# Causal attention and a ternary FFN on eight cores: first FFN tokens in four transposed pieces, token buffers moved, residual loads on GpSimd's queue

## The diff under test

Three things. `F_xq` and the tap buffers change places: `F_xq` now lies on `UT`, one buffer on each, and `F_hs`, `F_y` lie on `WvT`. The tokens of chunk 0 are no longer loaded by one transposing DMA after the attention steps, but by four of 128 rows each (`first_tokens`), behind the weight tiles of steps 27 to 30 in SyncE's program, and wait for the scores of block 27 instead of the last value product; their row maxima are loaded behind the fourth. The residual input `x` is loaded from GpSimd's queue, behind the stores of the same step, and no longer from SyncE's; with that SyncE also drops its wait for the value weights `WvT` ahead of the first FFN weights. GpSimd waits for the last value product, instead of the last scores, before it starts on the FFN.

```diff
-    foff = RU
+    foff = RWV          # F_hs, F_y, F_z0, F_Mx
...
-    foff = RWV
+    foff = RU
     F_xq = [F_(f"F_xq{i}", [128, ECH, 512], BF16) for i in range(2)]
...
     def sync_program(sp):
-        def load_x(g):
-            if g >= 2:
-                sp.wait_ge(xln_stored[g % 2], 16 * (g // 2))
-                sp.wait_ge(xqm_done, g - 1)
-            b, t = divmod(g, NT)
-            sp.dma_start(out=XS[g % 2][:], in_=x_d[b, t * 128:(t + 1) * 128, :]
-                         ).then_inc(xs_in[g % 2], 16)
...
-        sp.wait_ge(wv_in, 16 * ECH)
-        load_x(0)
-        load_x(1)
-        for I in range(NR):
-            for k in range(4):
-                load_weights(4 * I + k)
-            if I >= 2:
-                load_x(I)
...
+        def first_tokens(k):
+            sp.wait_ge(s_mm, NR - 4)
+            sp.wait_ge(xq_stored[k % 2], 16 * (k // 2 + 1))
+            sp.wait_ge(xq_stored[(k + 1) % 2], 16 * ((k + 1) // 2 + 1))
+            sp.dma_start_transpose(out=F_xq[0][:, :, 128 * k:128 * k + 128],
+                                   in_=s_xq[128 * k + 1:128 * k + 129, :]
+                                   ).then_inc(xq_in[0], 16)
+            if k == 3:
+                sp.wait_ge(m1_stored, 16)
+                sp.dma_start(out=F_m1[0][:], in_=s_m1[1:513].partition_broadcast(128)
+                             ).then_inc(m1_in[0], 16)
...
         def load_tokens(c):
-            if c == 0:
-                sp.wait_ge(v_mm, 2 * NR)
-            if c >= 2:
+            if c == 1:
+                sp.wait_ge(s_mm, NR)
+            else:
                 sp.wait_ge(w1_mm, HCH * (c - 1))
                 sp.wait_ge(hs_done, HCH * (c - 1))
...
+        for I in range(NR):
+            for k in range(4):
+                load_weights(4 * I + k)
+            if I >= NR - 5 and I < NR - 1:
+                first_tokens(I - NR + 5)
...
-        load_tokens(0)
         load_tokens(1)
...
     def tensor_program(pe):     # w1_group
-                pe.wait_ge(xq_in[c % 2], 16 * (c // 2 + 1))
+                pe.wait_ge(xq_in[c % 2], 16 * (c // 2 + 1) + (0 if c % 2 else 48))
...
     def gpsimd_program(pool):   # behind the loads of WvT
+        def load_x(g):
+            if g >= 2:
+                pool.wait_ge(xln_stored[g % 2], 16 * (g // 2))
+                pool.wait_ge(xqm_done, g - 1)
+            b, t = divmod(g, NT)
+            pool.dma_start(out=XS[g % 2][:], in_=x_d[b, t * 128:(t + 1) * 128, :]
+                         ).then_inc(xs_in[g % 2], 16)
+
+        load_x(0)
+        load_x(1)
...
             if I >= 3:
                 store_xq(I - 3)
+            if 2 <= I < NR:
+                load_x(I)
...
-        pool.wait_ge(s_mm, NR)
+        pool.wait_ge(v_mm, 2 * NR)
         pool.wait_ge(h0_done, 1)
```

More of the change, by code:

```diff
@@ L170, in build_program @@
     F_Mx = F_("F_Mx", [128, 512], BF16)
-    assert foff <= RG
+    assert foff <= RS
     foff = RG
@@ L347, in sync_program @@
                      ).then_inc(bvb_in, 16)
-        sp.wait_ge(wv_in, 16 * ECH)
-        load_x(0)
-        load_x(1)
-        for I in range(NR):
-            for k in range(4):
-                load_weights(4 * I + k)
-            if I >= 2:
-                load_x(I)
[L356 to L360, removed]
+        def first_tokens(k):
[6 more added lines that the diff above has]
+            if k == 3:
                 sp.wait_ge(m1_stored, 16)
-                sp.dma_start(out=m10[:], in_=s_m1[0:1].partition_broadcast(128)
-                             ).then_inc(m10_in, 16)
+                sp.dma_start(out=F_m1[0][:], in_=s_m1[1:513].partition_broadcast(128)
+                             ).then_inc(m1_in[0], 16)
         def load_tokens(c):
@@ L382, in load_tokens @@
                          ).then_inc(m1_in[par], 16)
+        for I in range(NR):
[3 more added lines that the diff above has]
+                first_tokens(I - NR + 5)
+            if I == NT:
+                sp.wait_ge(xq_stored[0], 16)
+                sp.dma_start_transpose(out=xq0[:], in_=s_xq[0:16, :]
+                                       ).then_inc(xq0_in, 16)
+            if I == NT + 11:
+                sp.wait_ge(m1_stored, 16)
+                sp.dma_start(out=m10[:], in_=s_m1[0:1].partition_broadcast(128)
+                             ).then_inc(m10_in, 16)
         def load_residual(j):
```

## What the kernel has to compute

```python
# x: (16, 2048, 1024) float32
def attn(X):
    q = X @ Wq.T + bq;  k = X @ Wk.T + bk;  v = X @ Wv.T + bv
    scores = q @ k.T / sqrt(1024)             # masked where j > i
    return softmax(scores, axis=-2) @ v       # softmax over the rows i
def bit_linear(x, w):                         # x in 8 bits per row, w in {-1, 0, 1}
    return act_quant(x) @ weight_quant(w).T
def ffn(x):                                   # w1: 1024 -> 4096, w2: 4096 -> 1024
    h = bit_linear(x, w1)
    h = silu(depthwise_conv1d(h, conv_w, conv_b))   # three taps along the sequence
    return bit_linear(h, w2)
x = layernorm(x + attn(x))
x = layernorm(x + ffn(x))
```

## The kernel as it stood

| | |
|---|---|
| time, median of 3 runs | 1513.97 us (1512.34 to 1516.25) |
| the profiled execution | 1517.45 us |
| span of its slowest core (core 5) | 1515.8 us |
| spans of all cores | 1500.9 to 1515.8 us |
| mean granted TensorE clock, core 5 | 0.975 |
| TensorE busy | 1427.3 us (94%) |
| VectorE busy | 1156.2 us (76%) |
| ScalarE busy | 956.8 us (63%) |
| GpSimd busy | 650.8 us (43%) |

### Profiler output for the unedited kernel

One profiled execution on the slowest core, in us unless ns is written; L12 is line 12 of the kernel. 1 busy time (PEld: TensorE's weight loads), 2 busy tenths in 40 slices (PEclk: granted clock), 3 DMA queues, 4 the chain that ended last, 5 costly groups with the idle time before them and its releaser, 6 DMA issues.

```text
span 1515.8 us, 28818 instructions; the slowest of 8 cores (1500.9 to 1515.8 us)
## 1 busy us (share of the span) xinstructions
PE 1427.3 (94%) x7162; PEld 652.8 (43%) x7162; DVE 1156.2 (76%) x2083; ACT 956.8 (63%) x1428; POOL 650.8 (43%) x1068
## 2 busy tenths in 40 slices
PE   6899999999999967769999999999999999999996
PEld 2444444444444523224444444444444444444442
DVE  1047767738877757889898898899899898898853
ACT  0125444426666537877777777777777777777642
POOL 6001112101112217876665565566656565555311
PEclk9899999999999889999999999999999999999998
DMA  9966888837777792010021021021031030010111
GB/s 124 168 189 212 240 272 267 266 130 238 257 245 265 268 198 84 1 36 1 29 63 57 29 70 50 29 77 43 29 84 37 29 91 29 29 56 29 56 70 42
DMA packets 83524, 170.27 MB, mean 112 GB/s; under 512 B 39024, under 2 KB 41360, under 8 KB 83360
## 3 DMA queue, kind: packets, MB, share of 16 engines
q1 hardware_dynamic: 66912, 128.57, 27.0%
q0 software_dynamic: 16448, 39.87, 11.2%
HBM read 132.72 MB, written 41.96 MB: 115 GB/s over the span
## 4 chain that ended last, share of the span: by engine, by line
PE 75%; DMA 8%; DVE 6%; issue 5%; ACT 3%; POOL 1%; SPq 1%; DVEq 0%; ACTq 0%; POOLq 0%
PE scores L630 28%; PE bank L596 24%; PE scores L459 6%; PE bank L435 5%; PE bank L484 5%; PE bank L423 5%; DMA STA<-w1t 3%; DMA STA<-w2t 2%; DVE F_y L883 2%; ACT F_g L1134 2%; DMA WqB<-wq 1%; DMA F_xq<-s_xq 1%; DVE misc L774 1%; DMA s_xln<-XS 1%; PE bank L615 1%
## 5 line engine op out<-in xcount | busy, mean ns | idle before, releaser
L596 PE MATMUL bank<-F_xq,W1q 128*128 128x512 bf16 (+1 forms) x2048 | 488.5, 383 | 30.6 <-DVE F_hs L874 19.2
L630 PE MATMUL scores<-W2q,F_g 128*128 128x512 fp8e4 x2048 | 477.6, 379 | 4.9 <-ACT F_g L1143 4.9
L1283 POOL TENSOR_TENSOR F_y<-F_y,F_z 128x512 f32<-128x512 f32 (+1 forms) x256 | 349.0, 1363 | 253.2 <-ACT F_z L1122 253.2
L596 PEld LDWEIGHTS bank<-F_xq,W1q 128*128 128x128 fp8e4 x2048 | 199.6, 99 | 285.2 <-issue 57.3
L630 PEld LDWEIGHTS scores<-W2q,F_g 128*128 128x128 bf16 x2048 | 200.0, 98 | 247.9 <-issue 7.8
L1114 ACT ACTIVATE F_y<-F_hs,cols 128x512 f32<-128x512 f32 x256 | 184.4, 720 | 162.7 <-DVE F_hs L874 148.4
L874 DVE TENSOR_TENSOR F_hs<-bank,F_m 128x512 f32<-128x512 f32 (+1 forms) x256 | 175.2, 684 | 74.4 <-PE bank L596 61.5
L1134 ACT ACTIVATE F_g<-F_y,cols 128x512 bf16<-128x512 f32 x256 | 184.0, 719 | 35.5 <-DVE F_y L883 34.1
L883 DVE SCALAR_TENSOR_TENSOR F_y<-F_hs,cols,F_y 128x512 f32<-128x512 f32 (+1 forms) x256 | 191.4, 748 | 1.6 <-POOL F_y L1283 1.6
L958 DVE TENSOR_TENSOR F_u<-F_g,F_sbc 128x512 int8<-128x512 bf16 x256 | 188.5, 741 | 2.1 <-ACT F_sbc L1150 2.1
L1143 ACT CAST F_g<-F_u 128x512 bf16<-128x512 int8 x256 | 154.6, 604 | 45.4 <-DVE F_u L958 45.0
(11 more groups left out here) (126 smaller groups left out, 1350.5 us busy)
## 6 DMA issues: line engine op xcount, KB each, us to landing
STA<-w1t SPq DMA_DIRECT2D x64, 512.0 KB, 6.4
STA<-w2t SPq DMA_DIRECT2D x48, 512.0 KB, 7.2
XS<-x SPq DMA_DIRECT2D x32, 512.0 KB, 4.5
s_xln<-XS POOLq DMA_DIRECT2D x32, 512.0 KB, 5.6
F_xt<-s_xln SPq DMA_DIRECT2D x32, 512.0 KB, 3.3
out<-F_xt SPq DMA_DIRECT2D x32, 512.0 KB, 2.7
XT<-xt POOLq DMA_DIRECT2D x32, 256.0 KB, 16.4
s_xq<-XQ POOLq DMA_DIRECT2D x32, 256.0 KB, 5.5
```

The source lines that it names most:

```text
L596: mm = pe.matmul(out=B[4 + (n + 2) % 3][:, 0:w], lhsT=W1q[:, e8, s * 128:(s + 1) * 128], rhs=F_xq[c % 2][:, e8, 512 - w:512], start=(e8 == ...
L630: mm = pe.matmul(out=B[2 * (j % 2) + h][:], lhsT=F_g[:, grow(c, cs), t * 128:(t + 1) * 128], rhs=W2q[:, cs, h * 512:(h + 1) * 512], start= ...
L1283: pool.tensor_tensor(out=y, in0=y, in1=F_z[n % 2][:, a:512], op=ALU.add).then_inc(tap0_done, 1)
```

## Timing with the edit

The kernel now needs 1.1% more time.

The kernel became slower. It takes 1532.13 us (median of 4 runs, 1529.64 to 1535.08) against 1514.32 us for the kernel before, measured beside it; the ratio is 1.0108, with a 95% interval of 1.0089 to 1.0126. In some executions the cores of one die ran at a lower granted clock and took longer; the ratios, the intervals and the medians of the kernel before leave these out. The profiled execution took 1531.41 us; the spans of its cores are 1514.4 to 1528.9 us, on average 1523.9 where the kernel before has 1507.8. In these two executions every core's span is longer than before, by 2.5 us (core 0) to 24.4 us (core 1) and by 16.1 us in the mean, so it isn't one unlucky core.

A forecast was written before the change was run, and what follows sets the result against it. TensorE was taken to bound the kernel nearly everywhere, but not where the change acts. First tap 9.5 us earlier, less about half a microsecond for GpSimd's waits: 1514.0 less 9 is 1505 us, range 1499 to 1512.

The forecast's parts named there:

- The first tokens would be in place before TensorE wants them: At the end of attention: four early transposed pieces put the tokens in place long before 551.4 us.
- So TensorE goes straight on, and what GpSimd's new waits cost is half a microsecond: From last attention product to first FFN product: TensorE doesn't stop; GpSimd's waits with residual loads cost about 0.5 us.
- The strongest rival: Last attention steps: four small transposes, 65 us, make weights 15 us late; about 1519 us; slower by over 0.3%: 0.07.
- The early tokens let ScalarE's first tap start 9.5 us earlier, and all that follows with it: FFN start: first tap moves from 567.3 to about 557.8 us, 9.5 us, and the shift reaches the end.
- The 11.32 us: Between last attention product and first FFN product: TensorE's wait for the transposed first tokens, not expected to be won fully.
- Dropping the wait for the value weights costs nothing: At the kernel's start: first weight tiles load beside value weights; 12.4 us of slack, so nothing or a few microseconds.

## Afterwards

### Why the prediction was wrong

The forecast was 1505 us, by 9 us faster, and the kernel took 1532.13 us, 17.8 us more than before. The main cause: the transpose of the second chunk of tokens, 1 MB that TensorE first reads some 90 us after it has landed, came to run ahead of the last row stores and residual loads instead of behind them, and what is in flight beside such a transpose lands late (a 512 KB store in up to 20.3 us, where the same stretch of the kernel before has 5.0 in the median). With that one transpose held back until the FFN had begun, and all else as changed, the kernel took 1517.87 us; with the transposes of the first two chunks replaced by plain copies of the same bytes it took 1513.69 us (the kernel before, beside these two: 1513.74 and 1516.14 us).

Point by point:

- *The first tokens would be in place before TensorE wants them.* Right: the mean wait for them fell from 6.6 us to nothing.
- *So TensorE goes straight on, and what GpSimd's new waits cost is half a microsecond.* This is the step that failed. I asked only whether GpSimd would be free for the next row, and took the stores and loads of the last steps at the speed that they had before. The change put a 1 MB transpose beside them, since the condition for chunk 1's tokens went from "behind the last residual load on this queue" to "after the last scores". TensorE then waited 13.9 us in the mean for the last rows, instead of 0.7. The move of the residual loads, which I had priced at half a microsecond, cost about 6 us when it was made alone (1519.86 us), in a kernel where it let both whole transposes run ahead too. The order had been given by the queue, not by a wait: moving the residual loads to another queue took it away, though each wait in the diff is sound. The diff showed it, and the profile before had a transpose of the same size that took 16.27 us to land in that very place.
- *Was it GpSimd's waiting for its own stores?* I held this first, and it fell: with the residual loads issued one step later GpSimd's next row no longer stood behind the store, and the kernel still took 1531.31 us. With plain copies GpSimd waited for its stores for 161.6 us in the mean of the cores, nearly as long as in the slow kernel (178.7), and the kernel wasn't slow.
- *The strongest rival: four small transposes, each nearly as dear as the whole one's 16.27 us, hold up the last weight tiles, 1519 us.* Half right in kind, and wrong in which transpose. (Its own terms, 15 us late in place of 11.3 on 1514, make 1518.) The pieces landed in 7.1 to 18.2 us each in the changed kernel. With the residual loads back on SyncE and all other parts of the change in, they landed in 4.4 to 8.9 us and the kernel took 1514.97 us, as fast as before the change: the last weight tiles landed late behind the fourth piece (ScalarE waited 7.65 us for one on core 2), and TensorE's wait for tokens of 6.6 us came back as a wait for residual rows of 7.0 us. Where the pieces were copied plainly as well, it was 3.6 us and 1513.62 us. So the pieces eat the gain; they don't make the loss.
- *The early tokens let ScalarE's first tap start 9.5 us earlier, and all that follows with it.* Too large even without any collision: with plain copies the first tap started at 559.3 us in the mean, before at 558.8. The 11.32 us were the wait of one core, the slowest; the mean over the eight is 6.6 us (1.1 on one of them). And behind that wait stood another, hidden one: the second FFN product needs the bank that VectorE frees with the last residual row, whose load can go out only when the store before it has landed. With plain copies TensorE began the FFN at 551.12 us on core 2 and then waited 2.56 us for that row. The residual loads on GpSimd also bring 5.8 us of waiting for the last `XT` tile, in exchange for 4.2 us elsewhere. The best ratio measured, with plain copies, was 0.2% faster.
- *Dropping the wait for the value weights costs nothing.* Right: the first value product starts at 87.7 us in the mean, before at 87.8.

The loss adds up. In the means over the cores of the two traced executions, TensorE's waits from 500 to 620 us grew from 23.1 to 31.7 us, those from 100 to 500 us from 6.7 to 9.6, those before 100 us from 20.6 to 21.8 and those after 620 us from 19.0 to 22.4: 16.1 us in all, with 16.2 us more until ScalarE's first tap and 16.1 us more of mean span.

The wait for the last `XT` tile at the change of sequences can be read off directly (timeline after, core 2; `XT` is the transposed input of attention, and the load of its last tile stands in GpSimd's program behind its wait for a store):

```profile
300.56 0.53 POOL L1224 DMA_DIRECT2D XS<-x  x1 [7.96 <-DMA s_xln<-XS]
301.42 0.53 POOL L1209 DMA_DIRECT2D XT<-xt  x1 [0.33 <-issue]
...
307.97 0.35 PE L445 MATMUL bank<-wv,XT 128*128 128x2 bf16 x8 [6.72 <-DMA XT<-xt]
```

Left open: why TensorE stands still for 6.2 us in the first token's products (1.4 before, 4.3 with chunk 1 held back, 2.4 with plain copies). It is large only where the transposed pieces and the residual loads on GpSimd are both in: with the loads back on SyncE it is 1.0, with the loads moved and no pieces 2.0. No run isolates its cause. The number of microseconds that each of the four pieces costs in the changed kernel, with the residual loads on GpSimd, wasn't measured alone either.

### What to carry to other kernels

When a DMA is moved to another queue, ask what stood behind it on the old one: an order that only the queue gave is lost without any wait in the diff being wrong. Give a prefetch that isn't needed soon a wait of its own that keeps it out of the busy stretch; here one such wait was worth about 14 us. And take the gain of a removed wait from the mean of all cores, and only down to the next wait that it hid.

### What the runs showed of the hardware

- A transposing DMA is far dearer beside other traffic than its bytes say. The same 1 MB at the same place, with the four pieces before it treated alike, landed in 18.0 to 27.1 us transposed and in 8.0 to 10.5 us copied (eight cores each); on core 2, 512 KB stores beside it took 19.3 against 5.6 us, a 512 KB load 16.3 against 4.0 us. It moves in small packets: 4090 of the 5336 packets on core 2 from 535 to 565 us were under 512 B, against 164 of 1317. Whether the packets or the transposing itself are the reason, these runs don't tell.
- The Trainium skill says in Advanced Engine Details and Errata, section X-Bar Transpose (TRN2), that transposing DMAs on this chip are as fast as regular ones. Beside the last stores, loads and weight tiles they were not: 27.1 against 9.0 us on core 2. With the transpose held back until the FFN had begun it landed in 5.9 to 10.1 us, no slower than the copy in its busier stretch; there the trace agrees. Where they differ, the measurement decides.
- Another queue is no other bandwidth. With the residual loads on GpSimd's queue their median from issue to landing was 6.5 us and not 4.5, and that of the row stores 6.8 and not 5.6 (the slowest core of each kernel); with the residual loads alone moved both were 6.3. The Trainium skill says the same in DMA: Bandwidth & Descriptors, section Rules for kernel authors: spreading transfers over the issuing engines doesn't help bandwidth, because all of them run on the same 16 DMA engines. The trace agrees with that.
